# The closing chain of a batch's first attention layer is moved beside the next batch's scores, and the interleaving of every pair of stages gets its own factors

**Profiler page.** One profiled execution on the slowest core, in us unless ns is written; L12 is line 12 of the kernel. 1 busy time (PEld: TensorE's weight loads), 2 busy tenths in 40 slices (PEclk: granted clock), 3 DMA queues, 4 the chain that ended last, 5 costly groups with the idle time before them and its releaser, 6 DMA issues.

```text
span 1285.0 us, 17158 instructions
## 1 busy us (share of the span) xinstructions
PE 1109.4 (86%) x4696; PEld 536.2 (42%) x4696; DVE 740.8 (58%) x1759; ACT 515.7 (40%) x1069; POOL 31.7 (2%) x31
## 2 busy tenths in 40 slices
PE   3987989997989979977888769899878999899697
PEld 1223434443356634643322233444433665356342
DVE  4863856534777557656753168664339675485512
ACT  3264146552334315224454531656340433342243
POOL 1000000000000000000000001000001000000000
PEclk8698979999999999998999979999989999899899
DMA  3523000000010010004100140000001000100000
GB/s 115 167 92 114 2 1 2 2 2 1 0 67 1 2 66 1 1 17 135 56 20 2 41 164 2 2 2 2 1 1 43 25 1 1 66 1 1 11 1 8
DMA packets 18818, 39.73 MB, mean 31 GB/s; under 512 B 3430, under 2 KB 15462, under 8 KB 17110
## 3 DMA queue, kind: packets, MB, share of 16 engines
q1 hardware_dynamic: 18716, 38.51, 9.5%
HBM read 30.91 MB, written 7.59 MB: 30 GB/s over the span
## 4 chain that ended last, share of the span: by engine, by line
PE 68%; DVE 15%; issue 7%; ACT 6%; DMA 3%; DVEq 1%; SPq 0%; ACTq 0%
PE bank L564 62%; DVE m_tok L1286 3%; PE bank L569 3%; PE bank L751 2%; ACT probs_a L974 2%; DVE vals L1366 1%; DMA experts<-w_in 1%; DVE x_tok L1219 1%; DMA k_scr<-probs_a 1%; DVE tiles_b L1412 1%; DMA region<-k_scr 1%; DVE ln_st_a L1208 1%; DVE region L1485 0%; DVE tiles_b L1624 0%; DVE tiles_b L1338 0%
## 5 line engine op out<-in xcount | busy, mean ns | idle before, releaser
L564 PE MATMUL bank<-region 128*128 128x128 f32 (+3 forms) x1120 | 259.3, 338 | 61.0 <-ACT probs_a L974 22.4
L1286 DVE TENSOR_REDUCE m_tok<-bank 128x1 f32<-128x512 f32 x256 | 169.0, 685 | 109.5 <-PE bank L564 103.0
L974 ACT ACTIVATE probs_a<-bank 128x512 f32<-128x512 f32 x256 | 149.6, 596 | 201.2 <-PE bank L564 200.1
L564 PEld LDWEIGHTS bank<-region 128*128 128x128 f32 (+2 forms) x1120 | 125.6, 149 | 231.8 <-ACT probs_a L974 76.2
L1135 ACT ACTIVATE probs_b<-bank,b1c 128x512 f32<-128x512 f32 x128 | 87.9, 687 | 168.5 <-PE bank L564 168.5
L1412 DVE TENSOR_TENSOR tiles_b<-bank,tiles_b 128x512 f32<-128x512 f32 x128 | 88.1, 688 | 100.9 <-PE bank L564 99.0
L564 PE MATMUL bank<-x_chan,experts 128*128 128x512 f32 x256 | 137.0, 619 | 6.6 <-DMA region<-k_scr 6.6
L564 PE MATMUL bank<-probs_b,experts 128*128 128x512 f32 x256 | 136.6, 616 | 2.7 <-ACT tiles_b L1142 1.8
L564 PE MATMUL bank<-tiles_b,experts 128*128 128x512 f32 x256 | 135.8, 612 | 0.1
L564 PE MATMUL bank<-experts,x_chan 128*128 128x512 f32 x256 | 124.7, 614 | 2.2 <-DVE vals L1366 1.5
L1045 ACT ACTIVATE p_ring<-p_ring,f_negmax 128x128 f32<-128x128 f32 (+3 forms) x128 | 71.4, 558 | 87.8 <-DVE f_negmax L1385 86.7
(11 more groups left out here) (214 smaller groups left out, 1124.6 us busy)
## 6 DMA issues: line engine op xcount, KB each, us to landing
experts<-w_in SPq DMA_DIRECT2D x4, 2048.0 KB, 8.0
experts<-ve_in SPq DMA_DIRECT2D x2, 2048.0 KB, 9.6
experts<-oe_in SPq DMA_DIRECT2D x2, 2048.0 KB, 14.0
region<-q_scr SPq DMA_DIRECT2D x4, 864.0 KB
region<-k_scr SPq DMA_DIRECT2D x4, 864.0 KB
k_scr<-probs_a SPq DMA_DIRECT2D x6, 384.0 KB, 4.1
k_scr<-p_ring SPq DMA_DIRECT2D x6, 384.0 KB, 12.0
region<-q_scr SPq DMA_DIRECT2D x4, 288.0 KB
```

What stands on the lines that cost most here:

```text
L564: return pe.matmul(o, lhsT=l, rhs=r, start=start, stop=stop, skip_group_check=True)
L974: act.activation(probs_a[:, j % RING_A, :], bank[st_bank(first, j)[0]][:], ACT.Exp).then_inc(s["st_exp"], 1)
L1286: dve.tensor_reduce(m_tok[:, n:n + 1], bank[s_bank(batch, first, u, n)[0]][:], AX.X, ALU.max).then_inc(s["s_max"], 1)
```

**Starting point.**

| | before |
|---|---|
| time, median of 3 runs | 1289.82 us (1286.89 to 1294.37) |
| profiled execution, its own time | 1286.74 us |
| its span in the trace | 1285.0 us |
| PE busy | 1109.4 us (86%) |
| DVE busy | 740.8 us (58%) |
| ACT busy | 515.7 us (40%) |
| chain that ended last: PE, DVE, issue, ACT, DMA | 68%, 15%, 7%, 6%, 3% |

**Task.**

```python
x = L0_attn_x                                   # (4, 512, 128), float32
x = _layernorm(x + _L0_attn_ref(x, ...))        # softmax attention, 16 heads of 8
x = _layernorm(x + _L0_ffn_ref(x, ...))         # causal attention, 8 heads of 64, 8 gated experts
x = _layernorm(x + _L1_attn_ref(x, ...))        # gated linear attention, one head
x = _layernorm(x + _L1_ffn_ref(x, ...))         # 8 experts of width 512, two best by router

def _L0_attn_ref(x, Wq, bq, Wk, bk, Wv, bv, Wo, bo, norm_q_w, norm_k_w):
    ...
    q = rmsnorm(q, norm_q_w)
    k = rmsnorm(k, norm_k_w)
    ...
    attn = jnp.einsum('bqhd,bkhd->bhqk', q, k) * scale
    attn = jax.nn.softmax(attn, axis=-1)
    out = jnp.einsum('bhqk,bkhd->bqhd', attn, v).reshape(B, S, D)
    return out @ Wo.T + bo
```

**Patch.** The closing chain of l0 becomes a generator of its own, `l0_end`. For the even batch it is taken out of l0 and runs unit by unit beside the first seven units of l0 of the odd batch, which are scores; for the odd batch it follows l0 as before. Its banks differ by batch (A2 and B7 for even, A0 and A1 for odd), so that the odd batch's scores can use A0 and A1. PE's wait for the whole of `l0_done` at the start of the odd l0 gives way to waits for what the scores overwrite; the wait for `l0_done` stands before the odd batch's first transposed score. The single constant `A_FIRST = 0.929` gives way to a table `PACE` with a constant for each pair of stages and factors on the unit times of stretches of units, so the order of units changes in every pair.

```diff
@@ -72,7 +72,7 @@
     tok_in=16, xb=1, proj=3, lin=4, msq=2, rs=4, qk_split=2, q_scr_out=16, k_scr_out=48, stack_a=16 * 3, stack_b=16 * 2,
     vaug=4, s_out=H0 * T, s_max=H0 * T, m_t=GROUPS, m_rows=GROUPS, m_out=GROUPS * 16, m_in0=16, m_in1=16, m_in2=16,
     m_in3=16, st_out=H0 * T, st_exp=H0 * T, pv=H0 * T, o_sb=GROUPS, o_t=GROUPS, o_norm=GROUPS, at_t=1, at_sb=1,
-    attn_y=1, l0_var=1, l0_rs=2, l0_out=1, l0_turn=1, l0_done=1, l0_link=44,
+    attn_y=1, l0_var=1, l0_rs=2, l0_out=1, l0_turn=1, l0_done=1, l0_link=44, l0_end_link=1 + 2 * T,
 
     fp=len(PROJ), fp_sb=TAKEN[-1], gate_p=1, gate_e=1, gate_done=1, ve=T * EF, ve_first=T,
     ve_sel=T * (EF - 1), vals_in=T, fs=HF * T, fs_max=HF * T, f_exp=HF * T, f_turn=HF * T, f_back=HF * T, fpv=HF * T, fo_in=DUOS,
@@ -91,8 +91,8 @@
 PER_PAIR = dict(chan_in=16, next_in=16, ve_in=16, oe_in=16, w1_in=16, w2_in=16)
 
 
-A_FIRST = 0.929
 LN_UNITS = 5
+L0_END = 2 + LN_UNITS
 PRELUDE = 6
 
 
@@ -102,8 +102,8 @@
     return [1.1, 1.1]
 
 UNIT_TIMES = dict(
-    l0=[0.3] * (2 * PRELUDE) + [5.0] * 4 + [1.04] * LEAD + [0.99] * (GROUPS * SLOTS) + [1.01] * (2 + LN_UNITS),
-    l0_odd=[1.04] * LEAD + [0.99] * (GROUPS * SLOTS) + [1.01] * (2 + LN_UNITS),
+    l0=[0.3] * (2 * PRELUDE) + [5.0] * 4 + [1.04] * LEAD + [0.99] * (GROUPS * SLOTS),
+    l0_odd=[1.04] * LEAD + [0.99] * (GROUPS * SLOTS) + [1.01] * L0_END,
     ffn=[1] + [1.09] * (len(PROJ) + 1) + [0.86] * (T * EF) + [0.5] * 2 + [t for u in range(STEPS) for t in step_times(u)]
     + [1, 1] + [1] * LN_UNITS,
     gla=[1.5] * 3 + [0.75] * 21 + [1.25] + [0.94, 0.94, 0.94, 1.25] * LEVELS + [1.15] * (8 + LN_UNITS),
@@ -111,14 +111,34 @@
 )
 
 
-def unit_order(a, b, b_begun, b_kept):
+PACE = {
+    ("l0_odd", "ffn"): (0.9290, [(27, 1.000), (38, 0.761), (38, 1.000), (7, 1.104)],
+        [(1, 0.828), (140, 1.000)]),
+    ("gla", "ffn"): (0.9584, [(13, 1.000), (11, 1.208), (1, 1.719), (49, 1.000)],
+        [(1, 1.000), (9, 1.062), (16, 0.440), (42, 1.000), (44, 1.746), (22, 1.000), (2, 2.029), (5, 0.443)]),
+    ("gla", "moe"): (0.9003, [(3, 1.449), (21, 1.000), (1, 0.640), (49, 1.000)],
+        [(3, 0.688), (32, 0.819), (32, 1.000), (3, 0.646), (5, 1.461)]),
+    ("l0", "moe"): (0.9581, [(12, 0.819), (4, 0.979), (27, 0.974), (76, 1.000)],
+        [(3, 1.000), (32, 0.895), (32, 0.615), (3, 1.042), (5, 1.158)]),
+}
+
+
+def paced(name, pace):
+
+    factors = [f for units, f in pace for _ in range(units)]
+    assert len(factors) == len(UNIT_TIMES[name]), (name, len(factors))
+    return [t * f for t, f in zip(UNIT_TIMES[name], factors)]
+
+
+def unit_order(a, b, a_begun, b_begun, b_kept):
 
 
     order, at = [], dict(a=0.0, b=0.0)
-    left = dict(a=list(UNIT_TIMES[a]), b=list(UNIT_TIMES[b])[b_begun:len(UNIT_TIMES[b]) - b_kept])
+    first, pace_a, pace_b = PACE[a, b]
+    left = dict(a=paced(a, pace_a)[a_begun:], b=paced(b, pace_b)[b_begun:len(UNIT_TIMES[b]) - b_kept])
     total = {n: sum(u) for n, u in left.items()}
     while left["a"] or left["b"]:
-        turn = "a" if left["a"] and (not left["b"] or at["a"] / total["a"] * A_FIRST <= at["b"] / total["b"]) else "b"
+        turn = "a" if left["a"] and (not left["b"] or at["a"] / total["a"] * first <= at["b"] / total["b"]) else "b"
         order.append(turn)
         at[turn] += left[turn].pop(0)
     return order
@@ -130,28 +150,32 @@
     assert units == len(UNIT_TIMES[name]), (name, units, len(UNIT_TIMES[name]))
 
 
-def side_by_side(name_a, stage_a, name_b, stage_b, tail=None, keep_tail=False):
-
-
-    begun = LN_UNITS if tail else 0
-    for _ in range(begun):
-        next(tail)
+def side_by_side(name_a, stage_a, name_b, stage_b, over_a=None, over_b=None, keep_tail=False):
+
+
+    a_begun, b_begun = L0_END if over_a else 0, LN_UNITS if over_b else 0
+    for _ in range(a_begun):
+        next(over_a)
+        next(stage_a)
+    for _ in range(b_begun):
+        next(over_b)
         next(stage_b)
-    for turn in unit_order(name_a, name_b, begun, LN_UNITS if keep_tail else 0):
+    for turn in unit_order(name_a, name_b, a_begun, b_begun, LN_UNITS if keep_tail else 0):
         next(stage_a if turn == "a" else stage_b)
     over = [(name_a, stage_a)] if keep_tail else [(name_a, stage_a), (name_b, stage_b)]
-    for name, stage in over:
+    for name, stage in over + ([("l0", over_a)] if over_a else []):
         assert next(stage, None) is None, name
     return stage_b
 
 
-def two_by_two(eng, pairs, l0, ffn, gla, moe):
+def two_by_two(eng, pairs, l0, l0_end, ffn, gla, moe):
 
     alone("l0", l0((0, 0), first=True))
     with eng.Fori(0, pairs) as p:
-        tail = side_by_side("l0_odd", l0((p, 1)), "ffn", ffn((p, 0)), keep_tail=True)
-        tail = side_by_side("gla", gla((p, 0)), "ffn", ffn((p, 1)), tail, keep_tail=True)
-        side_by_side("gla", gla((p, 1)), "moe", moe((p, 0)), tail)
+        odd = itertools.chain(l0((p, 1)), l0_end((p, 1)))
+        tail = side_by_side("l0_odd", odd, "ffn", ffn((p, 0)), over_a=l0_end((p, 0)), keep_tail=True)
+        tail = side_by_side("gla", gla((p, 0)), "ffn", ffn((p, 1)), over_b=tail, keep_tail=True)
+        side_by_side("gla", gla((p, 1)), "moe", moe((p, 0)), over_b=tail)
         with eng.If(p < pairs - 1):
             side_by_side("l0", l0((0, 2)), "moe", moe((0, 1), refill=True))
     alone("moe", moe((pairs - 1, 1)))
@@ -394,7 +418,9 @@
                     sp.wait_ge(s["st_out"], at("st_out", H0 * T))
                     fill_queries(1, *others)
                     fill_keys(1, *others)
-                yield from waits(2 + LN_UNITS)
+
+            def l0_end(batch):
+                yield from waits(L0_END)
 
             def ffn(batch):
                 at = counter(batch)
...
@@ -474,6 +500,10 @@
 
             return ((A1, B6)[j % 2], j - 1) if first else (A1, j)
 
+        def end_banks(par):
+
+            return (A0, A1) if par else (A2, B7)
+
         def turn_bank(first):
 
             return B7 if first else A1
@@ -482,9 +512,7 @@
 
             pair, which = batch
             if stage == "l0":
-                if which == 1:
-                    eng.wait_ge(s["l0_done"], counter((pair, 0))("l0_done", 1))
-                elif which == 2:
+                if which == 2:
                     eng.wait_ge(s["gla_done"], counter((pair, 1))("gla_done", 1))
             elif which == 0:
                 eng.wait_ge(s["l0_done"], counter((pair, 1))("l0_done", 1))
@@ -529,8 +557,10 @@
                 if first:
                     pool.wait_ge(loaded, all_loaded)
                 pool.tensor_tensor(x_tok[:, par], x_tok[:, par], w["bo_row"][:].unsqueeze(1).to_broadcast([P, T, P]), ALU.add).then_inc(s["xb"], 1)
-                for _ in range(len(UNIT_TIMES["l0_odd" if par else "l0"])):
-                    yield
+                yield from waits(len(UNIT_TIMES["l0_odd"]) - L0_END if par else len(UNIT_TIMES["l0"]))
+
+            def l0_end(batch):
+                yield from waits(L0_END)
 
             def ffn(batch):
                 at = counter(batch)
...
@@ -608,7 +638,12 @@
                     pe.wait_ge(s["stack_a"], at("stack_a", 16 * 3))
                     yield
                 else:
+                    before = counter((batch[0], batch[1] - 1))
                     pe.wait_ge(s["stack_a"], at("stack_a", 16 * 3))
+                    pe.wait_ge(s["s_max"], before("s_max", H0 * T))
+                    pe.wait_ge(s["st_exp"], before("st_exp", H0 * T))
+                    pe.wait_ge(s["m_rows"], before("m_rows", GROUPS))
+                    pe.wait_ge(s["o_norm"], before("o_norm", GROUPS))
                 for u in range(LEAD + GROUPS * SLOTS):
                     g, i = divmod(u, SLOTS)
                     if g < GROUPS and i < GROUP * T:
@@ -633,6 +668,8 @@
                     if u >= LEAD:
                         g, i = divmod(u - LEAD, SLOTS)
                         j = g * GROUP * T + min(i, GROUP * T)
+                        if i == 0 and g == 0 and par:
+                            pe.wait_ge(s["l0_done"], before("l0_done", 1))
                         if i == 0:
                             pe.wait_ge(m_in[g], at(f"m_in{g}", 16))
                             if g and not first:
@@ -665,17 +702,21 @@
                 if first:
                     pe.wait_ge(loaded, all_loaded)
                     pe.wait_ge(const_ready, CONSTS)
+
+            def l0_end(batch):
+                at, par = counter(batch), batch[1] % 2
+                turned, projected = end_banks(par)
                 pe.wait_ge(s["o_norm"], at("o_norm", GROUPS))
-                turn_tiles(bank[A0], lambda t: heads_out[:, t, :]).then_inc(s["at_t"], 1)
+                turn_tiles(bank[turned], lambda t: heads_out[:, t, :]).then_inc(s["at_t"], 1)
                 yield
                 pe.wait_ge(s["at_sb"], at("at_sb", 1))
                 for t in range(T):
-                    last = mm(bank[A1][:, t * P:(t + 1) * P], tiles_a[:, 1, t * P:(t + 1) * P], w["wo0"][:])
```

(31 more changed lines are left out.)

**Estimate beforehand.** The prediction took PE to bound most of the kernel, with idle time where the change acts; 2 + 4 + 5 = 11 us off 1289.8 gave 1279 us, eight times in ten between 1265 and 1292, faster by over 0.5% with 0.62.

**After the run.** Run time went down by 1.6%.

The kernel after takes 1269.65 us (median of 4 runs, 1263.99 to 1276.80) beside 1292.09 us for the kernel before (4 runs, 1286.89 to 1300.08). The ratio is 0.9844, 95% interval 0.9807 to 0.9880: faster by 1.6%, or 20 us. The profiled execution of after took 1273.88 us, with a span of 1272.1 us.

What follows compares the result with a forecast made beforehand.

Steps and rivals of the forecast that it cites:

- Seven scores beside the first closing chain give 2 us for batch 0.: Batch 0's closing chain: seven scores bring forward 2.7 us of PE work, less a longer chain; 2 us gained.
- the lengthening of the chain: Batch 0's closing chain: maxima that DVE takes between its steps lengthen it by perhaps 0.7 us.
- For batch 2, 4 us are gained, since moe closes beside l0's last units.: End of moe: 8 us of idle shrink beside l0's last transposed scores, but l0's chain follows the turn uncovered; 4 us gained.
- The rival of the prediction: Batch 2's chain loses moe's cover, 8.0 us on top, and new orders add waits: about 1298 us; slower by over 0.5%: 0.13.
- Reordering by the factors wins a little, an estimate of 5 us in all.: All interleaved pairs: better unit order wins back some PE idle time, 37 us in l0 beside moe; 5 us, the weakest term.

**Why the prediction was right in direction and wrong in the size of its parts.**

The prediction was 1279 us, range 1265 to 1292, with faster at 0.62. The kernel took 1269.65 us, 20 us less than before by the ratio, where 11 us were forecast: the direction and the range held, and the forecast gain was a little over half of the measured one.

**The main cause of the outcome.** The 20 us are PE's idle time taken out by the order of units: outside its matmuls PE stood for 175.6 us before and for 153.0 us after, with the same 4,696 matmuls. About 9 us are the tables for the two gla pairs, which work with or without the rest: alone they give a ratio of 0.9928, and gla beside moe takes 102 us instead of 105.5 in each of two passes, with the same 91 us of PE work. The other 10 us (ratio 0.9922 without the gla tables) come from the moved chain and the two l0 tables together, and from neither by itself: the moved chain alone costs 9 us (1.0071), and adding the two l0 tables to a kernel that has no moved chain costs 13 us (1.0029 instead of 0.9928), while with the chain moved they give 19 us (0.9922 instead of 1.0071).

**"Seven scores beside the first closing chain give 2 us for batch 0."** Right in kind, and too small for these traces to size. The first odd l0 ended 298.0 and 299.6 us from the start in two traces with the chain moved, and 299.3 and 301.4 us in two with the old order: some 1.5 us earlier, no more than two traces of one order differ. The brought-forward work is there (seven matmuls of 0.39 us run inside the chain); the lengthening of the chain was put too low: 1.5 us (8.9 instead of 7.4 us from the turned heads to `x_chan`), not 0.7. VectorE takes one maximum ahead of the residual sum (0.8 us later) and two between the layer norm's statistics and its normalization (another 0.5 us), and PE reaches ffn's first matmul later behind its scores.

**"For batch 2, 4 us are gained, since moe closes beside l0's last units."** The step held for move and table together, and it hid two effects of the opposite sign, each larger than their sum. The move by itself cost 10 us in that part: with plain tables the stretch from gla's end to ffn of batch 2 took 181.6 us instead of 171.7, for l0's chain, 11.1 us at 1.2 GHz, came behind moe's closing instead of beside it. The rival of the prediction said this, 8 us on top. Its 1298 us were meant for the whole change, and that the kernel with the moved chain alone took 1297.18 us is in part chance. The l0-moe table then gave 12.2 us back in the same stretch (169.4 us). Move and table together took 169.4, 169.1 and 166.7 us there in three traces, where two without either took 171.7 and 173.9 us: 4.4 us less on average. The whole kernel with both stood at a ratio of 0.9981 (0.9952 to 1.0010), 2.5 us gained for both batches where 2 + 4 = 6 had been summed, and the interval holds both. In the kernel after, PE worked 6.89 of the 10.00 us in which moe closes, before 1.73.

A part of that stretch, which the prediction did not price, is the turn of the loop. These are PE's first matmuls behind the branch (the number in brackets is the idle time before them) and loads of the next weights, before, with all factors but no moved chain, and in the kernel after:

```profile
737.76 0.38 SPq L304 DMA_DIRECT2D experts<-ve_in  x1
...
749.85 0.60 PE L564 MATMUL bank<-region 72*128 72x512 bf16 x1 [5.62 <-issue]
```

```profile
754.20 0.60 PE L584 MATMUL bank<-region 72*128 72x512 bf16 x1 [8.30 <-issue]
```

```profile
720.12 0.37 SPq L328 DMA_DIRECT2D experts<-ve_in  x1
720.53 0.42 SPq L329 DMA_DIRECT2D experts<-oe_in  x1
...
737.01 1.11 PE L599 MATMUL bank<-ident,tiles_a 128*128 128x128 f32 x4 [3.00 <-issue]
```

The weights of the next pass's ffn are loaded over moe's as soon as moe has used them. In after that load is issued at 720.12 us and is through before the turn, and PE stands for 3.0 us. Before, it was issued at 737.76 us and ran across the turn, and PE stood for 5.6 us. The eight traces fall in two groups: 2.8 to 3.0 us in the four kernels with the moved chain and an l0-moe table (the changed one or the one with the early closing), 5.1 to 8.3 us in the four others, whose loads of weights or of l0's rows were under way.

The traces show what PE does there. Its branch instruction at the turn lasts 3.64 to 3.85 us in the first four kernels (3.85 us in after) and 5.84, 6.02, 6.33 and 9.02 us in the others (6.33 us before, 9.02 us with all factors but no moved chain), while the branches of ScalarE and VectorE take 0.05 and 0.06 us. Inside PE's branch falls one packet of 16,384 bytes of the queue that the page of the profile calls "instruction". It starts 1.0 us behind the branch's start in the first four kernels and 3.4, 3.5, 3.8 and 6.3 us behind it in the others; from its start to the branch's end all eight need 2.4 to 2.9 us. So the difference between the groups is the time for which the fetch of instructions starts late while data are being loaded. The Trainium skill, page "Runtime: NRT & Kernel Launch", section "Instruction fetch mechanics", says that a taken branch to a place outside the pages held forces a fetch by DMA before execution goes on. That a packet of instructions falls inside PE's branch in all eight traces agrees with that. Between before and after, PE's idle time at the turn is 2.6 us less, which is over half of the 4.4 us.

**"Reordering by the factors wins a little, an estimate of 5 us in all."** This step failed in size and it is why the forecast was too small. It was called the weakest term, and nothing carried it: it was taken as one small sum over all stages instead of stage by stage. Measured, the gla tables gave 9 us alone and 10 us on top of everything else (0.9922 to 0.9844); the odd l0's table gave 8 us over the chain and the l0-moe table (0.9981 to 0.9922); the l0-moe table, which the prediction counted in part under batch 2, gave 12 us over the chain alone. Added up in one order: chain and l0-moe table 2.5 us, odd l0's table 7.6 us, gla tables 10 us, 20 us in all, where 6 + 5 had been forecast. The odd l0 beside ffn in the second pass, from ffn's first matmul to the end of l0, with the chain alone and with the chain and both l0 tables:

```profile
760.10:939.60 179.50, 167.65 (x777) 77.24 (x777) 105.81 (x240) 83.71 (x192) 5.39 (x5) 0.97 0.02 4
```

```profile
745.90:918.40 172.50, 163.72 (x775) 76.34 (x774) 106.17 (x239) 83.19 (x193) 5.43 (x5) 0.99 0.02 3
```

Idle time fell from 11.9 to 8.8 us: PE's waits for VectorE's `tiles_b` fell from 3.6 to 1.0 us and those for ScalarE's `probs_b` from 2.3 to 0.2 us, while those for the maxima rose. The 775 to 777 recorded matmuls themselves took 3.9 us less, at a clock of 0.99 instead of 0.97. The kernel after with plain times for l0 beside moe and only moe's last eight units begun early has the same odd l0's table, and it had 0.97 in this stretch as well:

```profile
744.80:920.10 175.30, 166.59 (x775) 77.31 (x774) 106.49 (x239) 83.23 (x192) 5.44 (x5) 0.97 0.02 3
```

At the same granted clock the table so takes 4.2 us out of 179.5, 3.1 us of them idle time; the other 2.8 us go with the clock. That PE was busy for 93 to 95% of this stage did not mean that order had nothing to give. A part comes back later: gla beside ffn took 177.2 and 175.6 us behind this table, 174.8 and 174.5 us behind the plain one.

Without the moved chain the same table does harm. With all factors but the chain in its old place this stretch was:

```profile
754.20:941.60 187.40, 173.48 (x784) 79.33 (x785) 110.67 (x246) 83.36 (x192) 5.39 (x5) 0.95 0.01 3
```

It took 187.4 us instead of the 179.5 that it took with the gla tables only, and here most of the difference is not idle time: PE stood for 13.9 us, with the gla tables only for 13.6 us, and its matmuls took 7.4 us longer at a clock of 0.95 instead of 0.99. In the first pass it was the other way round: 14.4 us idle instead of 10.6, at 0.97 instead of 0.95. The second pass with the gla tables only, then the first pass with the gla tables only and with all tables:

```profile
751.80:931.40 179.60, 166.04 (x784) 77.36 (x784) 109.37 (x246) 83.62 (x193) 5.43 (x5) 0.99 0.03 9
119.00:301.40 182.40, 171.77 (x784) 79.18 (x784) 109.19 (x246) 83.59 (x192) 5.44 (x5) 0.95 0.01 2
118.60:303.10 184.50, 170.08 (x784) 78.06 (x784) 109.51 (x246) 83.37 (x192) 5.39 (x5) 0.97 0.01 2
```

The branch at the turn adds 3.0 us (8.30 instead of 5.34 us idle). The loss of the whole kernel is not one of the clock alone: its runs at a granted clock of 0.938 took 1291.84 to 1292.82 us, those with the gla tables only at 0.937 1283.43 and 1284.70 us. Why the odd l0's table fits only the kernel with the moved chain was not taken apart; that the two l0 tables gain with it and lose without it is shown.

**What was overlooked.** The prediction priced the move and the factors as separate terms of one sum. They are not additive: from 1.0071 and 1.0029 alone a sum would have given 1.0%, 13 us slower, and together they are 1.6% faster.

**What to carry to other kernels.**

Where the order of two interleaved streams is fixed when the program is built, moving one chain shifts every balance behind it: judge the move and a fresh set of weights together, since here the move alone cost 0.7%, the new weights alone 0.3%, and both gave 1.6%. When a latency chain is taken from the end of one stage to the start of the next, ask what it had run beside there: it gains only if something else covers the old end as well (here moe's closing, started earlier under l0's last units). Put a large load so that it ends before a loop's turn (PE's branch took 3.85 us there instead of 6.33), and price reordering stage by stage from each stage's idle time, also where PE looks 95% busy.

**What the runs showed of the hardware.**

A turn of the loop cost PE 2.8 to 3.0 us of idle time with quiet queues and 5.1 to 8.3 us with large transfers under way, in eight traces of one turn each. PE's branch instruction itself lasted 3.64 to 3.85 us and 5.84 to 9.02 us, and the difference lies ahead of a packet of 16,384 bytes of instructions that falls inside it.

VectorE was held up by GpSimd's work on the other half of the same tile. In the kernel after, normalizing the first batch took 2.14 us while GpSimd added the bias to the other batch's tokens, and 1.11 us for the third batch, where GpSimd was idle:

```profile
124.15 2.14 DVE L1264 TENSOR_SCALAR x_tok<-x_tok,ln_mv_a,ln_r_a 128x128 f32<-128x128 f32 x4
124.18 1.26 POOL L559 TENSOR_TENSOR x_tok<-x_tok,bo_row 128x512 f32<-128x512 f32 x1 [62.16 <-DMA x_tok<-x_in]
...
745.15 1.11 DVE L1264 TENSOR_SCALAR x_tok<-x_tok,ln_mv_a,ln_r_a 128x128 f32<-128x128 f32 x4
```

In the first pass of this execution that 1 us lies on the closing chain. The Trainium skill, page "GPSIMD Engine Reference", section "Specifications", says that GpSimd's access to SBUF is shared with VectorE and that they collide for some of VectorE's instructions. The trace agrees: of the four VectorE instructions the first took 1.38 us, about as long as GpSimd's (1.26 us), and the three behind it 0.34 us each, as all four did for the third batch.

PE's clock can stand at its lower level for long in some executions and not in others with the same order of instructions: in after from 98 to 135 us, where the clock of the kernel with the moved chain and plain tables, the same up to there, fell only from about 117 us on. In the 8 us before 98 us PE had worked 5.10 us in after and 5.37 us there. From the start to ffn of batch 0 this execution took 129.1 us, those of the other kernels 117.0 to 120.5 us, so the stretch is worth some 9 us of it, an estimate. The clock is one reason why single runs of one kernel lie up to 21 us apart: the shortest and the longest run of the kernel with plain times for l0 beside moe and an early closing of moe, 1270.20 and 1291.70 us, had a mean granted clock of 0.941 and 0.922.
